# Cross-attention with a residual: VectorE instead of GpSimd adds the output bias to the residual

**Profiler page.** How to read it: one execution, slowest core, us unless ns; L and a number is a source line. 1 busy time by engine, 2 the same in 40 slices (tenths; PEclk the granted TensorE clock), 3 DMA queues, 4 the chain that set the end, 5 groups by cost and what they waited for, 6 DMA issues and landing times.

```text
span 1999.8 us, 45712 instructions
## 1 busy us (share of the span) xinstructions
PE 1973.5 (99%) x16568; PEld 1873.2 (94%) x16568; DVE 1204.5 (60%) x3266; ACT 1207.7 (60%) x4029; POOL 668.2 (33%) x1447
## 2 busy tenths in 40 slices
PE   8899999999999999999999999999999999899999
PEld 8899999999999999999999999999999998899999
DVE  8566666666666666666666666666666666633333
ACT  7566666666676666666666666667666666311111
POOL 0333333333333333333333333333333333333332
PEclk9899999999999999999999999999999999999999
DMA  8767777776777766767777677776767768576665
GB/s 320 141 125 124 124 129 129 126 125 124 123 128 129 127 123 124 123 123 129 129 129 125 123 123 128 125 125 122 125 118 114 118 124 161 148 239 220 232 221 185
DMA packets 170161, 286.43 MB, mean 143 GB/s; under 512 B 18496, under 2 KB 122432, under 8 KB 165728
## 3 DMA queue, kind: packets, MB, share of 16 engines
q1 hardware_dynamic: 169664, 283.46, 69.9%
q10 hardware_dynamic: 288, 0.26, 0.0%
HBM read 113.93 MB, written 43.91 MB: 79 GB/s over the span
## 4 chain that ended last, share of the span: by engine, by line
PE 95%; DVE 1%; DMA 1%; issue 1%; ACT 1%; SPq 0%; ACTq 0%; DVEq 0%
PE acc L957 72%; PE scores L1064 8%; PE scoresT L1079 7%; PE pv L1047 7%; DMA stacked<-qk 1%; PE acc L986 0%; ACT scores L691 0%; DVE neg_max L865 0%; PE scoresT L1001 0%; DVE wv_lo L787 0%; DMA spare<-in_L_xattn_w_k_ip_dram 0%; PE pv L986 0%; PE scores L1001 0%; PE scores L986 0%; PE pv L1001 0%
## 5 line engine op out<-in xcount | busy, mean ns | idle before, releaser
L691 ACT ACTIVATE scores<-scores,neg_max 128x248 f32<-128x248 f32 x1280 | 564.1, 441 | 271.3 <-DVE neg_max L865 271.2
L740 ACT ACTIVATE probsT<-scoresT 128x1024 f32<-128x1024 f32 x320 | 332.3, 1039 | 186.2 <-PE scoresT L1079 186.2
L569 POOL TENSOR_TENSOR shift<-neg_max,logs 128x8 f32<-128x8 f32 x320 | 64.6, 202 | 1038.5 <-ACT logs L704 954.7
L865 DVE TENSOR_REDUCE neg_max<-scores 128x4 f32<-128x992 f32 x320 | 377.7, 1180 | 0.0
L957 PE MATMUL acc<-cT_hi,wk_lo 128*128 128x248 f32 (+1 forms) x1304 | 362.1, 278 | 0.0
L957 PE MATMUL acc<-cT_hi,wk_hi 128*128 128x248 f32 x1280 | 358.2, 280 | 0.0
L957 PE MATMUL acc<-cT_lo,wk_hi 128*128 128x248 f32 x1280 | 355.2, 278 | 0.0
L957 PE MATMUL acc<-wv_hi,cT_hi 128*128 128x320 f32 x1024 | 321.6, 314 | 0.5 <-DVE wv_lo L787 0.4
L957 PE MATMUL acc<-wv_lo,cT_hi 128*128 128x320 f32 x1024 | 317.1, 310 | 0.0
L957 PE MATMUL acc<-wv_hi,cT_lo 128*128 128x320 f32 x1024 | 317.0, 310 | 0.0
L691 ACT ACTIVATION_READ_ACCUMULATOR scores<-scores,neg_max 128x1 f32 x1280 | 264.6, 207 | 0.0
(11 more groups left out here) (129 smaller groups left out, 4107.4 us busy)
## 6 DMA issues: line engine op xcount, KB each, us to landing
stacked<-qk SPq DMA_DIRECT2D x480, 256.0 KB, 5.8
ctx_in<-in_ctx_cols_dram SPq DMA_DIRECT2D x32, 1024.0 KB, 8.5
x_in<-in_x_cols_dram SPq DMA_DIRECT2D x32, 640.0 KB, 10.1
attn_dram<-attnT SPq DMA_DIRECT2D x160, 128.0 KB, 4.1
late<-attn_dram SPq DMA_DIRECT2D x30, 640.0 KB, 7.1
late<-in_x_dram SPq DMA_DIRECT2D x30, 640.0 KB, 5.1
out_dram<-x_in SPq DMA_DIRECT2D x16, 640.0 KB, 6.1
out_dram<-ctx_in SPq DMA_DIRECT2D x15, 640.0 KB, 6.0
```

The costliest lines, as they stand in the source:

```text
L569: nc.gpsimd.tensor_tensor(shift[:, r, :, :], neg_max[:, r, :, :], logs[:, r, :, :], ALU.subtract).then_inc(shift_step, 1)
L691: ins = nc.scalar.activation(scores[:, h, 0:TEXT], scores[:, h, 0:TEXT], ACT.Exp, bias=neg_max[:, r, 0, h:h + 1], accum_out=sums[:, r, 0, ...
L740: nc.scalar.activation(probsT[:, probs_slot(g), t, :, :], scoresT[:, :, :], ACT.Exp).then_inc(probsT_done, 1)
L865: nc.vector.tensor_reduce(neg_max[:, r, 0, :], scores[:, :, 0:TEXT], AX.X, ALU.max, negate=True).then_inc(max_done, 1)
```

**Timings so far.**

| what | value |
|---|---|
| time, median of 3 runs | 2002.84 us |
| profiled execution: its own time, and the span of its trace | 2001.76 us, 1999.8 us |
| PE busy | 1973.5 us (99%) |
| VectorE (DVE) busy | 1204.5 us (60%) |
| ScalarE (ACT) busy | 1207.7 us (60%) |
| GpSimd (POOL) busy | 668.2 us (33%) |
| chain that ended last | PE 95%, DVE 1%, DMA 1%, issue 1%, ACT 1% |
| load of a residual (`late<-in_x_dram`), 640 KB, x30 | 5.1 us to landing |
| PE waiting for the residual add in the drain (`PE acc L957 <- DVE x_in L929`) | 0.8 us, once |

**Computes.**

```python
q = _split_heads(hidden_states @ w_q, HEADS)
k = _split_heads(text @ w_k, HEADS)
v = _split_heads(text @ w_v, HEADS)
out_text = _merge_heads(_sdpa(q, k, v))
out_ip = _merge_heads(_sdpa(q, ip_h @ w_k_ip, ip_h @ w_v_ip, mask=mask_ip))   # heads split likewise
out = out_text + IP_SCALE * out_ip
out = out @ w_out + b_out
out = out + residual          # residual = x, (32, 256, 640) float32
```

**Change tried.** The five bias adds of the drain and the one in each batch of the output sweep leave GpSimd's program. VectorE does them: in the drain at the end of steps 0, 1, 3, 5 and 7, ahead of the residual add of that step, and in the output sweep between the residual adds of the third and the fourth group. The operands, the semaphores and the loads stay.

```diff
--- before.py
+++ after.py
@@ -579,29 +579,8 @@
                                                     columns[:, :, 0, :].bitcast(F32), ALU.subtract) \
                                 .then_inc(shift_step, 1)
 
-                        if not cur and s == 0:
-                            pool.wait_ge(bias_in, 16)
-                        if not cur and s in (0, 1, 3, 5, 7):
-                            with_bias((s + 1) // 2, (s + 1) // 2 % 2)
-
-                def with_bias(b, odd):
-
-                    if is_early(b):
-                        pool.wait_ge(res_early[odd], 16)
-                    else:
-                        pool.wait_ge(res_loaded[odd], 8 * (b - odd))
-                    as_rows = residual(b, odd).rearrange("p (t f) d -> p t f d", f=2)
-                    nc.gpsimd.tensor_tensor(as_rows, as_rows, bias_sb.unsqueeze(1)
-                                            .to_broadcast([P, QB, 2, HALF]), ALU.add) \
-                        .then_inc(res_ready, 1)
 
                 sweep(pool, period, apart=1, turns=TURNS)
-                
-                def out_period(b, odd):
-                    if not last(b):
-                        with_bias(b + 1, 1 - odd)
-
-                out_sweep(pool, out_period)
 
             def hi_of(turn, item):
 
@@ -899,6 +878,9 @@
                             attn_rest(0, 0)
                         if not cur and s == 0:
                             attn_rest(1, 1)
+                            dve.wait_ge(bias_in, 16)
+                        if not cur and s in (0, 1, 3, 5, 7):
+                            with_bias((s + 1) // 2, (s + 1) // 2 % 2)
                         if not cur and s < 2 * DRAINED:
                             ob, odd, n = drained(s)
                             with_residual(ob, odd, (n,))
@@ -918,6 +900,17 @@
                         nc.vector.tensor_copy(rows[:, n, :, :, :], turned[DH * n:DH * (n + 1), :, :].unsqueeze(1)
                                               .to_broadcast([DH, HC, QB, DH])).then_inc(shifts_in, 1)
 
+                def with_bias(b, odd):
+
+                    if is_early(b):
+                        dve.wait_ge(res_early[odd], 16)
+                    else:
+                        dve.wait_ge(res_loaded[odd], 8 * (b - odd))
+                    as_rows = residual(b, odd).rearrange("p (t f) d -> p t f d", f=2)
+                    nc.vector.tensor_tensor(as_rows, as_rows, bias_sb.unsqueeze(1)
+                                            .to_broadcast([P, QB, 2, HALF]), ALU.add) \
+                        .then_inc(res_ready, 1)
+
                 def with_residual(b, odd, groups):
 
                     if groups[0] == 0:
@@ -941,7 +934,10 @@
                 def out_period(b, odd):
                     if not last(b):
                         attn_rest(b + 1, 1 - odd)
-                    with_residual(b, odd, range(4))
+                    with_residual(b, odd, (0, 1, 2))
+                    if not last(b):
+                        with_bias(b + 1, 1 - odd)
+                    with_residual(b, odd, (3,))
 
                 out_sweep(dve, out_period)
 
```

**Forecast.** TensorE was taken as the limit in the output sweep, with time moving only in the drain: -4.1 - 1.7 - 0.8 + 1.9 + 0.4 = -4.3, so 1998.5 us, 8 times in 10 between 1995.8 and 2002.0.

**Effect.** The kernel needs nearly the same time, 0.26% less.

The changed kernel takes 1998.23 us (median of 9 runs, 1995.73 to 1999.86) against 2003.44 us for the kernel before in the same session (9 runs, 2001.91 to 2005.04). The ratio is 0.9974, with a 95% interval of 0.9965 to 0.9984: 5.2 us less, and by the interval between 3.2 and 7.0 us less.

What follows compares the result with a forecast made beforehand.

Steps and rivals of the forecast that it cites:

- the shifts of the last chunk: In the drain: with GpSimd silent, VectorE's shift copies were reckoned to come about 5.7 us earlier.
- the output sweep gives nothing: Output sweep: taking 2.97 us off GpSimd for each batch was expected to bring zero, since nothing waits there.
- a wait of 4.1 us: Drain: TensorE's one long wait, at the end of VectorE's stretched chain, was to go: -4.1 us.
- A wait of 0.8 us for the first residual add: Drain: the first residual add was to come 0.9 us earlier, ending this wait: -0.8 us.
- The lowered clock after the long wait: Drain: TensorE's clock, at 0.83 over 10 us after the long wait, was to recover: -1.7 us.
- a stop at the end of the drain: Step 7: VectorE waits in order for batch 4's residual, delaying the bank TensorE wants for batch 4: +1.9 us.
- A cost of 0.4 us: Drain, step 2: the maxima come some 0.6 us later, which may cost +0.4 us.
- The feared way to the other side: Drain: long wait stays and step 7's new stop brings a clock fall, about 2007 us; slower given 0.08.
- The other half of that fear: Drain: the long wait stays because ScalarE's softmax chain, not VectorE, sets it; part of the about 2007 us case.

**Why the prediction was right, and which of its terms were off.**

The forecast was 1998.5 us (1995.8 to 2002.0), and the measured time is 1998.23 us. The mechanism and the place were forecast rightly; that the medians meet within 0.3 us is in part luck, since single executions of one kernel differ by 4 us and the terms below sum to 1 us less than the medians show.

**The cause.** The kernel is faster because GpSimd no longer works on large SBUF tiles while VectorE has a chain to finish that TensorE waits for. This happens in the drain, the last period of the sweep over the batches, at about 1700 to 1750 us. There VectorE's splitting of an attention tile took 3.81 us beside GpSimd's bias add and takes 1.48 us without; four copies of the shifts took 3.65 us and take 1.24 us. Those two give back 4.7 us. Two earlier instructions, stretched to 3.84 and 2.34 us before, are back at 1.49 and 0.19 us, which is 4.5 us. VectorE pays 1.48 us for each of three bias adds up to there, 4.4 us, and 1.0 us less idle time makes up most of the rest: the shifts of the last chunk come 6.1 us earlier (28.46 instead of 34.52 us into the drain; forecast 5.7). TensorE's wait of 4.1 us for them is gone. With GpSimd made to run four more adds that nobody uses, at the same places, VectorE's two durations went back to 3.41 and 3.09 us, the wait returned with 2.3 us, and the kernel took 2004.91 us, slightly more than the 2003.16 us of the kernel before in that session.

**Where it acts.** It was forecast that the output sweep gives nothing. With only the sweep's adds moved the kernel took 2002.98 us against 2003.16 us (ratio 0.9999, 0.9990 to 1.0009); with only the drain's adds moved it took 1999.44 us (0.9981). In the sweep TensorE takes 2.2 us for each group and waits for nobody, and VectorE, idle 1.71 us ahead of a residual add, has room for a 1.48 us add between two of them.

**The terms.** Removed: a wait of 4.1 us, forecast 4.1. A wait of 0.8 us for the first residual add, forecast 0.8. The lowered clock after the long wait, forecast 1.7 us: in the kernel before, stretches of 2 us show where it was.

```profile
1732.00:1734.00 2.00, 1.72 (x8) 1.72 (x9) 1.12 (x3) 0.79 (x1) 0.00 (x0) 0.68 0.00 0
1734.00:1736.00 2.00, 2.00 (x9) 2.00 (x9) 0.00 (x0) 0.23 (x1) 0.00 (x0) 0.50 0.00 0
1736.00:1738.00 2.00, 2.00 (x16) 2.00 (x15) 0.49 (x1) 0.73 (x1) 0.00 (x0) 0.97 0.00 0
```

The third column from the right is the clock: (0.32 + 0.50 + 0.03) x 2 us is 1.7 us, and the changed kernel stands at 1.00 there. Added: a stop at the end of the drain, forecast 1.9 us, measured 2.1 us. Its mechanism was named rightly: in step 7 VectorE stood 3.97 us for the residual of batch 4 ahead of the residual add of batch 3's third group, which frees the PSUM bank for the first group of batch 4. With that one bias add put behind the residual adds of batch 3 the stop was gone, the drain was 2.19 us shorter, and the kernel took 1996.57 us.

**What missed.** A cost of 0.4 us was put in for the row maxima of step 2 coming later on VectorE. No wait of TensorE answers to it: they came 0.6 us later (VectorE's mask addition 14.41 us into the drain instead of 13.82), but TensorE's only wait for ScalarE's scores is 1.2 us in both kernels. A wait that the forecast did not have took about its size: 0.3 us in step 4, at 1723.50, for residual adds that stand behind a bias add on VectorE. The kernel with that one bias add put later has it too, and so has the kernel with only the drain changed; the kernel before has not. That the one has nearly the size of the other is luck. So the waits and the clock sum to -4.1 - 0.8 - 1.7 + 2.4 = -4.2 us, the drain between two fixed instructions shows -3.98 us, and the forecast had -4.3 us. The measured medians differ by 5.2 us, with an interval from 3.2 to 7.0 us. No cause was found for the other microsecond, and it need not have one: the interval holds 4 us, and the traced executions are 3.7 us apart (2001.76 and 1998.07 us), because that of the kernel before lies 1.7 us below its median. Ahead of the drain, where the change does nothing, the six profiles differ by up to 2.6 us (the drain starts between 1696.73 and 1699.28 us).

The feared way to the other side was a clock fall after the new stop. It is real, but was seen in one of two profiles: none in the changed kernel's, one that cost 1.7 us in that of the kernel with only the drain changed, after the same 2.1 us wait. How often it comes is not shown. The other half of that fear, a long wait that ScalarE's chain would keep up, did not come.

**What to carry to other kernels.**

An add moved from an engine with time to spare to a busier one can win when the one engine's instructions hold up the other's: look not for the busy shares but for instructions of VectorE that take two or three times their usual duration while a GpSimd instruction runs, and for a TensorE wait at the end of that chain. When work moves onto an in-order engine, check each wait that comes with it: put it behind everything that frees a bank for TensorE, unless its load has landed by then.

**What the runs showed of the hardware.**

In these rows GpSimd and VectorE do not slow each other; one stops the other until its instruction is over. Two pairs of rows of the kernel before (timelines of GpSimd, with its bias adds, and of VectorE, with the rest of the attention and a small addition):

```profile
1702.24 2.95 POOL L594 TENSOR_TENSOR x_in<-x_in,bias 128x1280 f32<-128x1280 f32 x1
...
1712.28 2.94 POOL L594 TENSOR_TENSOR ctx_in<-ctx_in,bias 128x1280 f32<-128x1280 f32 x1
```

```profile
1702.70 3.84 DVE L935 TENSOR_TENSOR wk_lo<-attn_raw,wq_hi 128x1280 fp32r<-128x1280 f32 x1 [1.44 <-ACT wq_hi L749]
...
1712.93 2.34 DVE L871 TENSOR_TENSOR ip_shifted<-ip_scores,neg_max 128x32 f32<-128x32 f32 x1
```

An addition of 128 x 32, 0.19 us elsewhere, ends at 1715.27, just after GpSimd's add ends at 1715.22. The large one ends at 1706.54, which is GpSimd's end (1705.19) plus 1.35 us, nearly its whole undisturbed 1.49. Of the two bias adds that GpSimd made back to back from 1724.06, the second took 4.13 us instead of 2.97: VectorE's instruction, held up by the first, was served before it, and the four shift copies then ended at 1732.23, 1.11 us after that second add (1731.12).

```profile
L594 POOL TENSOR_TENSOR late<-late,bias x30: 2962/2972/4134, 1724.1 to 1984.6; 128x1280 f32<-128x1280 f32 x30
```

The line gives the shortest, the middle and the longest duration in ns. The Trainium skill says this in SBUF — State Buffer, "SBUF: two separate sides": the pair of ports that both use is an exclusive lock, held for the whole instruction, and the other engine fully blocks; these rows agree.

It does not hit every VectorE instruction. The residual add, with one input in PSUM, takes its usual 0.49 us in the middle of a GpSimd add (kernel before, 1800.35 to 1803.32, first row; VectorE, second row):

```profile
1800.35 2.97 POOL L594 TENSOR_TENSOR late<-late,bias 128x1280 f32<-128x1280 f32 x1 [6.42 <-DMA late<-in_x_dram]
```

```profile
1800.92 0.49 DVE L929 TENSOR_TENSOR ctx_in<-acc,late 128x320 f32<-128x320 f32 x1 [1.71 <-PE acc L957]
```

The Trainium skill, SBUF — State Buffer, "Who interferes with whom", states that a VectorE instruction with at most one SBUF input, outside the 2-port modes, does not contend with GpSimd; this row agrees, and the additions and the subtraction above, with two SBUF inputs, are on the other side of that line. The shift copies have a single SBUF input and were held up all the same (3.65 instead of 1.25 us), so the number of inputs alone does not decide; in which mode they ran no trace shows. It also works the other way. In the changed kernel VectorE's bias add runs from 1710.34 to 1711.82, and a tiny GpSimd subtraction inside it ends at 1711.88, taking 0.59 us instead of 0.20:

```profile
1711.29 0.59 POOL L569 TENSOR_TENSOR shift<-neg_max,logs 128x8 f32<-128x8 f32 x1 [8.63 <-ACT logs L683]
```

TensorE's clock went to about half (0.50 to 0.52, the lower of its two levels, 1.2 GHz) after the 4.1 us wait in both profiles that have it, after one of two waits of 2.1 us, and not after the 2.3 us of the kernel with the extra adds (1.00 from 1730 to 1736 us). So a wait of 2.1 us cost 2.1 us in one profile and, with the 1.7 us lost to the clock, nearly 4 us in another. That this widens the spread of the times is likely, not shown.
